# A 3x3 convolution cut into blocks of 8 rows without overlap, with the edge rows' missing part from a halo tile

### What is the reference?

```python
pooled = x_norm.mean(axis=(2, 3))                 # x_norm = group norm of x, 8 groups of 2 channels
routing = softmax(pooled @ fc_w.T + fc_b, axis=1)  # 3 experts
kernels = einsum('bn,noihw->boihw', routing, w_experts)
xp = pad(x_norm, ((0, 0), (0, 0), (1, 1), (1, 1)), mode='reflect')
out = x + conv3x3(xp, kernels) + bias              # per sample
```

### Which lines change?

A sample is cut into 64 blocks of 8 rows that do not overlap, in 16 groups of 4. The product of a block gives its 6 inner rows whole; its rows 0 and 7 lack the taps that fall on the neighbouring blocks. The 8 rows that lie around the four blocks of a group (one above and one below each) are loaded into one halo tile of 128 partitions, which gets its own high and low parts and nine matmuls with a block-diagonal matrix `t_wide`. ACT moves this product to `rest`; the inner rows of a block are moved by ACT, and its 32 edge partitions by DVE, which adds `rest` to them. POOL stores the edge rows with two DMAs per block, and fills the end columns of both parts in one instruction. The statistics run one group and a sample ahead, in three parts of 48, 12 and 4 blocks; the sums, `fc_input` and the mixed weights stand at other places of the turns, and `mixed_taps` (DVE) and `spread_taps` (POOL) are added for each sample. The first load is 64 blocks in place of 85 tiles.

The diff, cut to its core, with the lines that it adds (a line of "..." stands for what is left out, and for removed lines, which the kernel before shows):

```diff
+QUAD = 4
...
+        def dram_halo(row):
+            reach = (QUAD - 1) * ROWS * W
+            whole = bass.AP(tensor=x.tensor, offset=0,
+                            ap=[[H * W, C], [ROWS * W, QUAD], [1, (B - 1) * C * H * W + H * W - reach]])
+            return whole[:, :, bass.ds(row * W, W)]
...
+            def load_halo(src, m, e, mirrored=False):
+                if not mirrored:
+                    sp.dma_start(halo[e:P:2, m],
+                                 dram_halo(src)).then_inc(halo_loaded, 16)
+                    return
+                for j in range(QUAD):
+                    if e == 0:
+                        row, last = (src + 1 if j == 0 else src + j * ROWS - 1), j == 0
+                    else:
+                        row, last = (src + SPAN - 2 if j == QUAD - 1 else src + (j + 1) * ROWS), j == QUAD - 1
+                    sp.dma_start(halo[2 * j + e:P:ROWS, m], dram_rows(x, row, 1)
+                                 ).then_inc(halo_loaded if last else mirror_loaded[e], 16)
             first_loads(sp, 0)
...
+            def turn(h, m, loads=True, stores=True, top=False, bottom=False):
...
+                    if loads:
+                        sp.wait_ge(lo_ready, g * QUAD + i + 1)
+                        sp.wait_ge(x_loaded[i], loaded)
+                        load(sp, at, ahead, i)
+                    if i == 0:
+                        sp.wait_ge(halo_lo_ready, g + 1)
+                        sp.wait_ge(halo_loaded, halos)
+                        load_halo(above, m, 0, top)
+                    if i == 1:
+                        load_halo(below, m, 1, bottom)
...
+            def spread_taps(s, first=False):
+                pool.wait_ge(t_parts_ready, s + 1)
+                if not first:
+                    pool.wait_ge(edge_conv_done, s * GROUPS)
+                shape = [P, 2 * KW, ROWS, C]
+                nc.gpsimd.tensor_tensor(t_wide[:], t_parts[:].bitcast(F32).unsqueeze(2).to_broadcast(shape),
+                                        own[:].unsqueeze(1).unsqueeze(3).to_broadcast(shape), ALU.mult
+                                        ).then_inc(t_wide_ready, 1)
...
+            def store_edges(dst, i, fixed=None):
+                awaited(edge_ready, edge_count, fixed)
+                for e, row in ((0, 0), (1, ROWS - 1)):
+                    pool.dma_start(dram_rows(out, dst + i * ROWS + row, 1),
+                                   results[INNER + e * C:INNER + (e + 1) * C, i]).then_inc(edge_stored[i], 16)
+            def ends(i, fixed=None):
+                awaited(lo_ready, block_count, fixed)
+                nc.gpsimd.tensor_copy(xs[:, :, i, 0:W + 2:W + 1], xs[:, :, i, 2:W:W - 3]).then_inc(ends_ready, 1)
+            def halo_ends(m, fixed=None):
+                awaited(halo_lo_ready, halo_count, fixed)
+                nc.gpsimd.tensor_copy(hs[:, m, :, 0:W + 2:W + 1], hs[:, m, :, 2:W:W - 3]).then_inc(halo_ends_ready, 1)
...
+            def turn(g, m, edges=True, last=False, spread_of=None, deviation_of=None):
...
+                if edges:
+                    dst = first_row(pool, g - 1, "store_at")
+                for i in range(QUAD):
+                    if edges:
+                        store_edges(dst, i, fixed((g - 1) * QUAD + i + 1))
+                    ends(i, fixed(g * QUAD + i + 1))
+                    if i == 0 and spread_of is not None:
+                        spread_taps(spread_of)
+                    if i == 2 and deviation_of is not None:
+                        inverse_deviation(deviation_of)
+                if not last:
+                    halo_ends(1 - m)
...
+            PASSES = ((HI, HI), (LO, HI), (HI, LO))
+            def edge_conv(s, q, m, used_bank=True, fresh_taps=False):
+                g = s * GROUPS + q
+                pe.wait_ge(halo_ends_ready, g + 1)
+                if used_bank:
+                    pe.wait_ge(rest_ready, g - 1)
+                if fresh_taps:
+                    pe.wait_ge(t_wide_ready, s + 1)
+                for k in range(KW):
+                    for w, part in PASSES:
+                        mm = pe.matmul(edge_acc[:, m, :], t_wide[:, w * KW + k].rearrange("p a c -> p (a c)"),
+                                       hs[:, m, part, k:k + W],
+                                       start=k == 0 and w == HI and part == HI, stop=k == KW - 1 and part == LO)
+                mm.then_inc(edge_conv_done, 1)
+            def conv(s, q, i, fresh_banks=False, fresh_weights=False, last_of_sample=False):
+                n = (s * GROUPS + q) * QUAD + i
+                pe.wait_ge(ends_ready, n + 1)
                 if not fresh_banks:
...
+                    pe.wait_ge(y_ready, n - QUAD + 1)
+                    pe.wait_ge(edge_ready, n - QUAD + 1)
                 for k in range(KW):
                     if fresh_weights:
                         pe.wait_ge(weights_ready, s * KW + k + 1)
...
+                    for w, part in PASSES:
+                        mm = pe.matmul(acc[:, i, :], (w_hi, w_lo)[w][:, k, :], xs[:, part, i, k:k + W],
+                                       start=k == 0 and w == HI and part == HI, stop=k == KW - 1 and part == LO)
                     if last_of_sample and k < KW - 1:
                         mm.then_inc(shift_done, 1)
                 mm.then_inc(conv_done, 1)
+            def group(s, q, m):
+                edge_conv(s, q, m)
+                for i in range(QUAD):
+                    conv(s, q, i)
...
+                edge_conv(s, GROUPS - 2, 0)
+                for i in range(QUAD):
+                    if not last and i == 1:
+                        sum_means(s + 1)
+                    if not last and i == 3:
+                        sum_variance(s + 1)
+                    conv(s, GROUPS - 2, i)
+                edge_conv(s, GROUPS - 1, 1)
+                if not last:
+                    sum_logits(s + 1)
+                for i in range(QUAD):
+                    conv(s, GROUPS - 1, i, last_of_sample=i == QUAD - 1)
...
+            def halo_high(s, g, m, top=False, bottom=False, fixed=False):
+                for e, mirrored in ((0, top), (1, bottom)):
+                    if mirrored:
+                        act.wait_ge(mirror_loaded[e], (QUAD - 1) * 16 * (s + 1))
+                awaited(halo_loaded, halo_count, 2 * 16, 2 * 16 * (g + 1) if fixed else None)
+                act.activation(hs[:, m, HI, 1:W + 1], halo[:, m], ACT.Identity,
+                               bias=neg_mean[:, bass.ds(s, 1)]).then_inc(halo_hi_ready, 1)
+            def edge_rest(s, g, m, reused=True, fixed=False):
+                if reused:
+                    act.wait_ge(edge_ready, (g - 1) * QUAD)
+                awaited(edge_conv_done, edge_conv_count, 1, g + 1 if fixed else None)
+                act.activation(rest[:, m], edge_acc[:, m, :], ACT.Identity,
+                               bias=rest_bias[:, bass.ds(s, 1)]).then_inc(rest_ready, 1)
+            def result(s, g, i, first=False, fixed=False):
                 if not first:
                     act.wait_ge(y_stored[i], 16 * g)
...
+                awaited(conv_done, conv_count, 1, g * QUAD + i + 1 if fixed else None)
+                act.activation(results[0:INNER, i], acc[0:INNER, i, :], ACT.Identity,
+                               bias=out_bias[0:INNER, bass.ds(s, 1)]).then_inc(y_ready, 1)
...
+            def turn(s, q, m, first=False, before=None, after=None, bottom_next=False, halo_next=True, sums=False, last=False, reused=True):
+                g = s * GROUPS + q
+                at = ring_start(act, g)
+                before = s if before is None else before
+                fixed = not halo_next
+                edge_rest(before, g - 1, 1 - m, reused and not first, fixed)
+                if sums:
+                    exponentials(s)
+                for i in range(QUAD):
...
+            def low(s, g, at, i):
+                dve.wait_ge(hi_ready, g * QUAD + i + 1)
+                dve.scalar_tensor_tensor(xs[:, LO, i, 1:W + 1], slot(at, i), neg_mean[:, bass.ds(s, 1)],
+                                         xs[:, HI, i, 1:W + 1].bitcast(F32), ALU.add, ALU.subtract
                                          ).then_inc(lo_ready, 1)
...
+            def halo_low(s, g, m):
+                dve.wait_ge(halo_hi_ready, g + 1)
+                dve.scalar_tensor_tensor(hs[:, m, LO, 1:W + 1], halo[:, m], neg_mean[:, bass.ds(s, 1)],
+                                         hs[:, m, HI, 1:W + 1].bitcast(F32), ALU.add, ALU.subtract
+                                         ).then_inc(halo_lo_ready, 1)
+            def edges(g, m, i, first=False):
+                dve.wait_ge(conv_done, g * QUAD + i + 1)
+                dve.wait_ge(rest_ready, g + 1)
+                if not first:
+                    dve.wait_ge(edge_stored[i], 2 * 16 * g)
+                dve.tensor_tensor(results[INNER:P, i], acc[INNER:P, i, :], rest[i * EDGES:(i + 1) * EDGES, m],
```

(176 more changed lines are left out.)

414 lines of the change are left out of this document (202 added, 212 removed).

### What did one profiled run look like?

One profiled execution on the slowest core, in us unless ns is written; L12 is line 12 of the kernel. 1 busy time (PEld: TensorE's weight loads), 2 busy tenths in 40 slices (PEclk: granted clock), 3 DMA queues, 4 the chain that ended last, 5 costly groups with the idle time before them and its releaser, 6 DMA issues.

```text
span 2976.6 us, 62984 instructions
## 1 busy us (share of the span) xinstructions
PE 2882.0 (97%) x12386; PEld 2327.1 (78%) x12386; DVE 2020.5 (68%) x3260; ACT 1774.7 (60%) x2769; POOL 456.2 (15%) x2779
## 2 busy tenths in 40 slices
PE   0799999999999999999999999999999999999999
PEld 0588888888888888888888888888888888888887
DVE  5767667676766767667676766767667676776532
ACT  0466666666666666666666666666666666666665
POOL 0111111111111111111111111111111111111111
PEclk9999999999999999999999999999999999999999
DMA  9676777777777777776777777777777777777433
GB/s 293 176 220 210 222 221 212 221 212 221 216 217 222 212 221 213 221 222 212 222 211 221 219 216 218 215 218 214 219 221 213 221 213 221 221 213 221 143 93 93
DMA packets 349452, 625.71 MB, mean 210 GB/s; under 512 B 44176, under 2 KB 44192, under 8 KB 349440
## 3 DMA queue, kind: packets, MB, share of 16 engines
q1 hardware_dynamic: 342112, 613.06, 68.6%
q10 hardware_dynamic: 6048, 11.01, 1.3%
q0 software_dynamic: 1280, 1.50, 0.2%
HBM read 356.97 MB, written 268.44 MB: 210 GB/s over the span
## 4 chain that ended last, share of the span: by engine, by line
PE 95%; DMA 3%; SPq 1%; DVE 1%; issue 1%; ACT 0%; DVEq 0%; POOL 0%; ACTq 0%; POOLq 0%
PE acc L330 94%; DMA tiles<-x_dram 2%; SPq L201 0%; DVE stats L449 0%; SPq L212 0%; SPq L192 0%; PE small L309 0%; DVE x_lo L441 0%; DMA out_dram<-results 0%; PE small L310 0%; PE small L314 0%; ACT results L373 0%; PE small L318 0%; ACT x_hi L364 0%; DVE small L511 0%
## 5 line engine op out<-in xcount | busy, mean ns | idle before, releaser
L330 PE MATMUL acc<-x_hi,w_hi 128*128 128x512 f32 x4080 | 1616.0, 396 | 4.2 <-DVE w_lo L522 4.2
L330 PE MATMUL acc<-x_lo,w_hi 128*128 128x512 f32 x4080 | 1618.0, 397 | 0.0
L330 PE MATMUL acc<-x_hi,w_lo 128*128 128x512 f32 x4080 | 1608.7, 394 | 0.0
L373 ACT ACTIVATE results<-acc,numbers 128x512 f32<-128x512 f32 x1360 | 938.0, 690 | 1109.7 <-PE acc L330 1106.6
L441 DVE SCALAR_TENSOR_TENSOR x_lo<-tiles,numbers,x_hi 128x512 fp32r<-128x512 f32 x1360 | 1016.0, 747 | 490.6 <-ACT x_hi L364 433.3
L449 DVE BATCH_NORM_STATS2 stats<-tiles (+2 forms) x1360 | 931.5, 691 | 403.6 <-DMA tiles<-x_dram 389.5
L364 ACT ACTIVATE x_hi<-tiles,numbers 128x512 fp32r (+1 forms) x1360 | 970.5, 714 | 25.2 <-DVE numbers L476 25.2
L330 PEld LDWEIGHTS acc<-x_hi,w_lo 128*128 128x128 f32 x4080 | 770.6, 189 | 184.5
L330 PEld LDWEIGHTS acc<-x_hi,w_hi 128*128 128x128 f32 x4080 | 770.4, 189 | 182.9 <-issue 4.3
L330 PEld LDWEIGHTS acc<-x_lo,w_hi 128*128 128x128 f32 x4080 | 767.9, 188 | 181.6
L278 POOL CAST x_lo<-x_lo 128x2 fp32r<-128x2 f32 x1360 | 260.8, 192 | 2407.6 <-DVE x_lo L441 2407.6
(11 more groups left out here) (53 smaller groups left out, 127.5 us busy)
## 6 DMA issues: line engine op xcount, KB each, us to landing
tiles<-x_dram SPq DMA_DIRECT2D x1318, 256.0 KB, 4.0
out_dram<-results SPq DMA_DIRECT2D x1360, 192.0 KB, 3.6
tiles<-x_dram ACTq DMA_DIRECT2D x42, 256.0 KB, 12.2
out_dram<-results POOLq DMA_DIRECT2D x32, 32.0 KB, 3.4
results<-selections_dram POOLq DMA_DIRECT2D x1, 216.0 KB, 6.0
consts<-constants_dram POOLq DMA_DIRECT2D x1, 195.0 KB, 7.3
results<-expert_rows_dram POOLq DMA_DIRECT2D x1, 27.0 KB, 6.8
results<-bias_dram POOLq DMA_DIRECT2D x1, 0.1 KB, 7.4
```

What stands on the lines that cost most here:

```text
L330: mm = pe.matmul(acc[:, i, :], w[:, k, :], part[:, i, k:k + W], start=k == 0 and w is w_hi and part is x_hi, stop=k == KW - 1 and part is ...
L373: act.activation(results[:, i], acc[:, i, :], ACT.Identity, bias=out_bias[:, 0:1]).then_inc(y_ready, 1)
```

### How long did it take before?

| what | value |
|---|---|
| median of the timed runs | 2986.57 us |
| the profiled execution | 2978.25 us, span 2976.6 us |
| PE busy | 2882.0 us (97%), 12,386 matmuls |
| DVE busy | 2020.5 us (68%) |
| ACT busy | 1774.7 us (60%) |
| POOL busy | 456.2 us (15%) |
| DMA moved | 625.71 MB, mean 210 GB/s |
| chain of waits, by engine | PE 95%, DMA 3% |

### What happened to the run time?

Change in run time: -2.6%.

The changed kernel takes 2910.70 us (median of four runs, 2904.01 to 2911.98), against 2986.93 us for the kernel before: 0.9742 of its time, with a 95% interval of 0.9725 to 0.9759. That is 76 us less. It lies inside the predicted range, 51 us above the predicted 2860 us.

A forecast was written before the change was run, and what follows sets the result against it. The prediction took PE to bound the kernel once the first sample is loaded. Its terms summed as 2986.6 - 169 - 18 + 4 + 60 = 2863 us; it predicted 2860 us, between 2795 and 2940.

The forecast's parts named there:

- fewer matmuls: On PE: 80 products per sample in place of 85, so 720 of 12,240 matmuls go, at 0.235 us each: 169 us less.
- The start: First load, bound by loading: 64 of 85 tiles take about 18 us off, the extra tap matrix puts some 4 us back.
- The change of sample: PE waits about 4 us at each of 15 changes for the logits' input, last in DVE's turn: 60 us more.
- DVE's room: DVE's 13 wide operations per group, 0.60 to 0.65 us apart, take 8.1 us and fit PE's 10.6 us, tightly at changes.
- The other side: POOL: at 1.4 us per edge-row store a group takes over 12.2 us, kernel about 3200 us; slower by over 0.5%: chance 0.09.

### Why was the prediction right, and which of its terms was too small?

**The main cause: fewer matmuls.** The prediction took 720 of 12,240 matmuls off at 0.235 us, 169 us. The kernel before with 80 tiles per sample (its last rows left out), so with the new number of matmuls and nothing else of the change, took 2815.0 us, 0.9406 of the time before; from the first product to the last it became 166 us shorter. That is the gain of the change; with a sooner start and dearer changes of sample, 76 us are left of it in the whole time (2910.7 us against 2986.9 us). PE bounds the loop before and after: between two changes of sample the changed kernel's PE is busy 143 of 143 us at full clock.

**The start.** The prediction took 18 us off for a shorter first load and gave 4 us back for the tap matrix. Measured, the first product starts at 81.3 us in place of 96.3 us, 15 us sooner: 16.6 us up to the sum of the means, less 1.7 us for the longer chain from there to the first product. This fits, but only to some us: it compares one execution of each kernel, and in variants of the changed kernel with the same first load the first product starts between 79.9 and 87.7 us.

**The change of sample: the term that was too small.** The prediction gave each of 15 changes 4 us of waiting, because the logits' input stands at the end of DVE's last turn. That mechanism is there, and nearly of the size forecast: PE waits 53.8 us for it, 3.6 us per change. The 4 us were put, not added up from operations, so that they came so near is in part luck. With the input made two blocks earlier the wait is gone and the kernel takes 2868.3 us in place of 2910.7 us. But a change costs more than this. Against the kernel before with 80 tiles the changed kernel loses 2816.1 - 2708.8 = 107 us from the first product to the last, where the prediction had 60 us. The 47 us between are nearly all that the forecast missed. Against the changed kernel without logits and new weights for samples 1 to 15 the loss is 120 us, 8.0 us per change in place of 4; some 10 us of that do not show in the 107 us because at full clock the changed kernel's products start 232.5 ns apart on average and those of the kernel before 233.4 ns. Two things were left out of the term:

- the matmuls after the wait run at half speed. At the change looked at, PE's granted clock was 1.00 before the wait of 3.8 us and 0.53 for 3.5 us behind it; the matmuls started 0.43 us apart in place of 0.23 us, and the four blocks took 10.0 us in place of 8.4 us. With the wait filled by repeated matmuls the clock stayed at 1.00 there and the blocks took 8.4 us. The clock fell at 14 of the 15 waits for the logits (at the last change the wait was 1.0 us and it did not) and once behind a wait for the weights; over the trace the products at the lower clock lost 27 us. The Trainium skill, "TensorE: Matmul & The Clock Gate", section "What's actually happening", knows two levels, 1.2 and 2.4 GHz, and says that an idle PE falls to the lower one; these rows agree.
- the weights come late a second time: 23.2 us, 1.5 us per change, in front of the first block of the new sample. DVE mixes the taps first, then the weights, and splits the weights only behind the edge rows and low part of the next block and the edge rows of the one after. One operation of the mixing was stretched from 0.35 to 1.43 us by POOL's spreading of the taps; with that operation done in another form the wait fell to 9.9 us and the kernel took 2889.9 us, 0.9690 of the kernel before in place of 0.9742.

The wait for the logits, the lower clock and the wait for the weights are 53.8 + 27 + 23.2 = 104 of the 120 us; the other 16 us were not traced to a step. With logits, tap mixing and weight mixing of samples 1 to 15 left out, the kernel took 2784.6 us: the whole cost is behind these steps.

**DVE's room.** The prediction said 8.1 us of DVE per group, from 0.60 to 0.65 us from start to start. The rows show more. The additions of the edge rows, on 32 partitions from partition 96 on and with an operand in PSUM, start 0.73 us ahead of the next operation, and a statistics operation ahead of such an addition 0.72 us. What keeps them from overlapping their neighbours is not shown; an operand in PSUM alone does not, since an operation of 0.29 us of the weights' splitting, with one too, started 0.21 us ahead of the next (at 969.36 and 969.57 us). From the edge rows of one group to those of the next at 976.06 and 985.18 us, a group takes 9.1 us of the 10.5 us that PE takes. It fits, as forecast: with the work of the change of sample left out, PE was busy 999 of 1000 us beside a DVE that was busy 870 us. But the 1.4 us left per group are little to work off what a change adds. At the change looked at, DVE began the edge rows of the last block at 952.2 us, 3 us after PE had finished that block.

**The other side.** The strongest way to a slower kernel was POOL, if a store of edge rows cost it 1.4 us. The forecast itself went by 1.05 us, 0.51 us of idle time and 0.54 us of the store; but that idle time, by its row, was a wait for ACT's result and not the cost of a store. In the trace two stores of a block start 0.74 us apart (at 968.19 and 968.93 us), POOL is busy 44% of the span, and no wait of PE between the changes of sample ends on it.

### What carries over to other kernels?

In a loop that PE fills, a product less is worth its full spacing, here 0.231 us, however much work goes to other engines in its place, as long as each of them ends its share of a turn in less than PE's. What is lost is lost at the seams: look there for each small operation that PE asks for, and count what stands ahead of it in the order of its engine, not its own length; here four wide operations stood before one of 0.22 us, and two stores on POOL before one that makes its input. A wait of PE costs more than its length if the clock falls behind it (here 27 us beside 77 us of waiting), and a removed wait partly returns at the next step of the same chain (28 of 54 us here), so a chain is sized to its end.

### What did the runs show of the hardware that was not expected?

- An operation of DVE with two operands in SBUF (128x128, float32, result in PSUM) took 1.43 us in each of 16 samples where POOL's two-operand operation of 1.49 us had started 0.2 us before it, and 0.35 us in the kernel before, which has no such operation on POOL. Operations of DVE with one operand in PSUM kept their 0.62 us beside the same POOL operation. The Trainium skill, "SBUF — State Buffer", section "SBUF: two separate sides", says that DVE operations with two SBUF inputs and GpSimd operations take a shared pair of ports as an exclusive lock for the whole instruction, and the loser blocks. The rows agree: the stretched operation ended 0.16 us after POOL's.
- Waits of PE of the same length may or may not lower its clock. In the changed kernel all 14 waits of 3.4 to 3.8 us were followed by slow matmuls. Of the waits of about 2 us some were and some were not: in the changed kernel, from 969.7 to 975 us, behind a wait of 2.0 us, the granted clock was 1.00; in the kernel whose longer wait was filled, waits of 2.0 to 2.2 us with PE busy on both sides were followed by the lower clock in 8 of 15 changes, at one of them 0.51 in the 3.5 us behind a wait of 2.17 us, while at another, of 1.99 us, it stayed at 1.00. In the changed kernel, at 791.5 us, slow matmuls followed a wait of 1.8 us. What decides it these runs do not show.
